# Graph in blocks of 125 tokens, 16-bit one-hot matrices, degrees as columns, three hop buffers, g through DRAM

## The edit

Graph indices are split by blocks of 125 tokens instead of 128 (ten equal blocks), with two chunks a bucket instead of three. In `project_and_count` the slot values and the iota are 16-bit and every value is repeated four times along the innermost dimension; both one-hot matrices are 16-bit, a comparison covers five blocks (1,280 elements), and ScalarE makes the 32-bit copy for the sparse weight, where it made a 16-bit copy for the counts before. GpSimd's products and bias addition go to VectorE. The sparse weight has 9 x 9 blocks of 125 in place of 8 x 8 of 128 and is kept in rows, so `serve` reads plain slices of it and waits for one unit at a time in its first chunk. The sort's comparison is 16-bit in the same way. `graph_layer` computes degrees straight into a column, has three buffers for the high and low parts, leaves out the update and the clearing ahead of the first hop, and stores g to DRAM (`scratch_x2`), from where `route` loads it. `move` is one transfer in two pieces, 112 and 13 rows.

```diff
 TC = 10
 LAST = N - (TC - 1) * P
+TP = N // TC
 EPS = 1e-5
 EP, EK = 125, 160
 NBUCK = TC * TC
-HOME = 3
+WB = -(-D // TP)
+EVEN = TP // 16 * 16
+HOME = 2
 NST = HOME * NBUCK
 NOV = 160
 NCH = NST + NOV
-assert E // P < NOV and EP * EK == E and EK < 256 and NOV < 256
+assert E // P < NOV and EP * EK == E and EK < 256 and NOV < 256 and TC * TP == N and TP <= P
...
+def nodes(c):
+    return slice(c * TP, (c + 1) * TP)
+def move(e, out, in_, sem):
+    e.dma_start(out[0:EVEN], in_[0:EVEN]).then_inc(sem, 16)
+    return e.dma_start(out[EVEN:TP], in_[EVEN:TP]).then_inc(sem, 16)
...
-    SLOTS, Q, GW, HC, RING = 4, TC // 2, 2, 2 * HOME, 3
+    SLOTS, HB, HOT, PAIR = 4, TC // 2, 3, 2
+    UN = HB * HOME
...
-        iot = p.sb("iot", [P, P])
-        hs, hdb = p.sb("hs", [P, RING, HC, P], BF16), p.sb("hdb", [P, RING, HC, P], BF16)
-        hd, ws = p.sb("hd", [P, RING, HC, P], F32R), p.sb("ws", [P, RING, HC, 2, P], F32R)
-        wacc = p.sb("wacc", [P, 2, D])
+        iot = p.sb("iot", [P, P], BF16)
+        hs, hd = p.sb("hs", [P, HOT, UN, P], BF16), p.sb("hd", [P, HOT, UN, P], BF16)
+        hr, ws = p.sb("hr", [P, PAIR, UN, TP], F32R), p.sb("ws", [P, PAIR, UN, 2, TP], F32R)
+        wacc = p.sb("wacc", [P, 2, WB * TP])
...
-            def count(n):
-                g, b, r = groups[n], n % 2, n % RING
-                e.wait_ge(*cast[g])
+            def count(sub):
+                i, h, f = sub
+                g, n = (i, h), nth[sub]
+                b, r = n % 2, turn[g] % HOT
+                if f == 0:
+                    e.wait_ge(*target[g])
                 if n >= 2:
-                    e.wait_ge(*noted[groups[n - 2]])
-                for d in range(GW):
+                    e.wait_ge(*noted[subs[n - 2]])
+                for d in range(blocks(*sub, TC)):
                     for c in range(HOME):
-                        u = d * HOME + c
-                        m = e.matmul(pc[b][:, d], hs[:, r, u], hdb[:, r, u], start=c == 0, stop=c == HOME - 1)
+                        u = (f + d) * HOME + c
+                        m = e.matmul(pc[b][0:TP, d, 0:TP], hs[:, r, u, 0:TP], hd[:, r, u, 0:TP],
+                                     start=c == 0, stop=c == HOME - 1)
                 m.then_inc(counted.sem)
-                if g in scaled.value:
-                    e.wait_ge(*scaled[g])
-                    e.wait_ge(*scaled_pl[g])
-                    before = [h for h in weighed if turn[h] < n and turn[h] % 2 == b]
-                    if before:
-                        e.wait_ge(*added[before[-1]])
-                    for d in range(GW):
+                if sub in wth:
+                    n, r = wth[sub], kept[g] % PAIR
+                    if f == 0:
+                        e.wait_ge(*cast[g])
+                        e.wait_ge(*scaled_low[g])
+                        e.wait_ge(*scaled[g])
+                    if n >= 2:
+                        e.wait_ge(*added[weighed[n - 2]])
+                    for d in range(blocks(*sub, WB)):
                         for c in range(HOME):
-                            u = d * HOME + c
-                            m = e.matmul(flat(pw[b][:, d]), hd[:, r, u], flat(ws[:, r, u]),
+                            u = (f + d) * HOME + c
+                            m = e.matmul(cell(n % 2)[:, d].rearrange("p a n -> p (a n)"), hr[:, r, u], flat(ws[:, r, u]),
                                          start=c == 0, stop=c == HOME - 1)
                     m.then_inc(ended.sem)
...
-                q = 0
+                at_ = {k: [] for k in U}
+                for f, k in zip([sub for sub in subs if sub[0] == c], (1, 2, 3, 5, 6, 7) if c else (5, 5, 6, 6, 7, 7)):
+                    at_[k].append(f)
...
+            def make_real(g):
+                n = kept[g]
+                if n >= PAIR:
+                    e.wait_ge(*ended[last_weighed(weighty[n - PAIR])])
                 e.wait_ge(*target[g])
-                e.activation(flat(hdb[:, r]), flat(hd[:, r]).bitcast(F32), ACT.Copy).then_inc(cast.sem)
-                if g in scaled.value:
-                    for u in range(HOME):
-                        c = cut(*g).start + u
-                        a = e.activation(ws[:, r, u, 0], hs[:, r, u], ACT.Copy, scale=whi[:, c:c + 1].bitcast(F32))
+                e.activation(hr[:, n % PAIR], hd[:, turn[g] % HOT, :, 0:TP], ACT.Copy).then_inc(cast.sem)
+            def scale(g, from_, to):
+                n = kept[g]
+                for u in range(from_, to):
+                    c = first(g) + u
+                    a = e.activation(ws[:, n % PAIR, u, 0], hs[:, turn[g] % HOT, u, 0:TP], ACT.Copy,
+                                     scale=whi[:, c:c + 1].bitcast(F32))
+                if to == UN:
                     a.then_inc(scaled.sem)
...
+            def note(sub):
+                i, h, f = sub
+                nb = blocks(*sub, TC)
+                e.wait_ge(*counted[sub])
+                e.activation(c16[0:TP, h * HB + f:h * HB + f + nb, nodes(i)], pc[nth[sub] % 2][0:TP, 0:nb, 0:TP],
                              ACT.Copy).then_inc(noted.sem)
...
+            for n, (i, h) in enumerate(groups):
+                if h == 0 and i + 1 < TC:
+                    split_at(i + 1)
+                g = groups[n + 1] if n + 1 < len(groups) and groups[n + 1] in kept else None
+                if g:
+                    make_real(g)
+                note((i, h, 0))
+                if g:
+                    scale(g, 0, UN // 2)
+                note((i, h, 2))
+                if g:
+                    scale(g, UN // 2, UN)
+                note((i, h, 4))
...
             def hot(n):
-                i, q = groups[n]
-                r = n % RING
-                if n >= RING:
-                    g = groups[n - RING]
-                    e.wait_ge(*(ended if g in ended.value else counted)[g])
-                col = iot[:].unsqueeze(1).broadcast_to([P, HC, P])
-                e.tensor_tensor(hs[:, r], wide(slots[:, cut(i, q), 0], HC), col, ALU.is_equal).then_inc(source.sem)
-                e.tensor_tensor(hd[:, r], wide(slots[:, cut(i, q), 1], HC), col, ALU.is_equal).then_inc(target.sem)
-
-            def add(n):
-                i, q = groups[n]
-                if (i, q) in added.value:
-                    e.wait_ge(*ended[i, q])
-                    if q == 0 and i >= 2:
+                g = groups[n]
+                if n >= HOT:
+                    e.wait_ge(*counted[last_sub(groups[n - HOT])])
+                    if groups[n - HOT] in kept:
+                        e.wait_ge(*scaled[groups[n - HOT]])
+                by4 = lambda t: t.rearrange("p u (k f) -> p u k f", f=4)
+                col = by4(iot[:].unsqueeze(1).broadcast_to([P, UN, P]))
+                for t4, t, sem in ((s4, hs, source), (d4, hd, target)):
+                    val = t4[:, first(g):first(g) + UN].unsqueeze(2).broadcast_to([P, UN, P // 4, 4])
+                    e.tensor_tensor(by4(t[:, n % HOT]), col, val, ALU.is_equal).then_inc(sem.sem)
+            def low(n):
+                g = groups[n]
+                if g in kept:
+                    k = kept[g]
+                    if k >= PAIR:
+                        e.wait_ge(*ended[last_weighed(weighty[k - PAIR])])
+                    e.wait_ge(*source[g])
+                    e.tensor_tensor(ws[:, k % PAIR, :, 1], hs[:, n % HOT, :, 0:TP],
+                                    wlo[:, first(g):first(g) + UN].unsqueeze(2).broadcast_to([P, UN, TP]),
+                                    ALU.mult).then_inc(scaled_low.sem)
...
+            def rebase(c):
+                t = xr[0:rows_of(c), c % 3]
+                e.wait_ge(*x_in[c % 3][c])
+                e.tensor_tensor(t, t, bias[0:rows_of(c)], ALU.add).then_inc(based.sem)
...
-            e.tensor_tensor(hot[:], key[:].unsqueeze(1).broadcast_to([EP, NBUCK, EK]),
-                            iob[0:EP, :].unsqueeze(2).broadcast_to([EP, NBUCK, EK]), ALU.is_equal)
+            by4 = lambda t: t.rearrange("p b (k f) -> p b k f", f=4)
+            e.tensor_tensor(by4(hot[:]), by4(keyb[:].unsqueeze(1).broadcast_to([EP, NBUCK, EK])),
+                            iob[0:EP].unsqueeze(2).broadcast_to([EP, NBUCK, EK // 4, 4]), ALU.is_equal)
...
-    HOPS, HALF = 4, TC // 2
-    HWID = (HALF * P, N - HALF * P)
+    HOPS, HALF, RING = 4, TC // 2, 3
+    HWID = (HALF * TP, HALF * TP)
...
+            e.dma_start(flat(gw[:]), dram["gate_w"][0:1].broadcast_to([P, 2 * NH])).then_inc(gld.sem, 16)
             for c in T:
-                e.dma_start(g[0:rows_of(c), c], dram["x1"][tokens(c)]).then_inc(x1s.sem, 16)
+                move(e, g[:, c], dram["x1"][nodes(c)], x1s.sem)
...
+            for c in T:
+                if c == 0:
+                    e.wait_ge(*rest_out[HOPS - 1, 1])
+                elif c == HALF:
+                    e.wait_ge(*last_out["g"])
+                move(e, dram["x2"][nodes(c)], g[:, c], stored.sem)
+            e.wait_ge(*stored[TC - 1])
...
-            for t in range(NT):
```

(157 more changed lines are left out.)

220 lines of the change are left out of this document (105 added, 115 removed).

## The computation

```python
# layer 0, four hops over the graph (width 512)
deg  = segment_sum(ones, col); dis = max(deg, 1) ** -0.5
x1   = layernorm(x) @ W1 + b1; g = x1
for kk in range(4):
    alpha = tanh(g[col] @ gw[:512] + g[row] @ gw[512:] + gb)
    g = g + segment_sum((dis[row] * dis[col])[:, None] * alpha * g[row], col)
x = x + concat([x1, g]) + attention0(layernorm(x))
x = x + experts(layernorm(x))
# layer 1, a sparse 1024 x 1024 weight from the same edge list
W = zeros(1024, 1024).at[row, col].add(nnz_weight)
x = x + layernorm(x) @ W.T + bias + attention1(...)
x = x + gated_mlp(layernorm(x))
```

## Baseline

| what | us |
|---|---|
| median of 3 runs (lowest, highest) | 2742.0 (2729.34, 2742.49) |
| the profiled execution: its time, its span | 2722.21, 2719.7 |
| TensorE matmul busy over the span | 2289.7 (84%) |
| VectorE busy over the span | 1697.5 (62%) |
| ScalarE, GpSimd busy over the span | 1011.2 (37%), 389.3 (14%) |
| four hops, 905 to 1230 us: TensorE, VectorE, ScalarE busy | 299.99, 228.38, 138.59 |

### Profiler output for the unedited kernel

The page is one execution under the profiler, slowest core; times in us unless marked ns, Lnnn a source line. Parts: engine busy times, 40 slices in busy tenths (PEclk is TensorE's granted clock), DMA queues, the critical chain, the costliest instruction groups (busy, mean ns, idle before and its releaser), DMA issues. The chain is left out here.

```text
span 2719.7 us, 33920 instructions
## 1 busy us (share of the span) xinstructions
PE 2289.7 (84%) x12790; PEld 2013.6 (74%) x12790; DVE 1697.5 (62%) x2675; ACT 1011.2 (37%) x1551; POOL 389.3 (14%) x332
## 2 busy tenths in 40 slices
PE   0689999994885799996289999994979999979898
PEld 0669999993664677775268888883759999977697
DVE  8865656657886777666179999995653333335422
ACT  0612322323442444441078888884112222222120
POOL 0257760003772000000200000001100000000000
PEclk9899999996998899995589999996999999999999
DMA  0252211103232000006555455514421111124314
GB/s 18 75 162 51 62 39 42 62 12 135 95 106 89 8 9 1 8 1 206 224 192 184 156 179 192 180 49 178 147 101 59 36 59 46 36 75 148 108 71 128
DMA packets 100987, 253.41 MB, mean 93 GB/s; under 512 B 16507, under 2 KB 43506, under 8 KB 100822
## 3 DMA queue, kind: packets, MB, share of 16 engines
q1 hardware_dynamic: 90006, 230.24, 24.2%
q0 software_dynamic: 10816, 20.99, 2.8%
HBM read 289.28 MB, written 81.27 MB: 136 GB/s over the span
## 5 line engine op out<-in xcount | busy, mean ns | idle before, releaser
L1955 DVE TENSOR_TENSOR ex_wl<-ex_raw,ex_wh 128x1024 fp32r<-128x1024 f32 x324 | 375.9, 1220 | 59.2 <-ACT ex_wh L2022 58.5
L2022 ACT ACTIVATE ex_wh<-ex_raw 128x1024 fp32r<-128x1024 f32 x324 | 329.4, 1059 | 94.4 <-DMA ex_raw<-in_experts 58.6
L953 POOL DMA_INDIRECT scratch_slots<-pay,idx x160 | 198.5, 1241 | 60.3 <-issue 60.3
L1284 DVE TENSOR_TENSOR m_kvf<-m_bank,m_bkv 128x256 f32<-128x256 f32 (+1 forms) x160 | 67.8, 424 | 222.2 <-PE m_bank L1189 222.0
L1437 PE MATMUL gl_bank<-gl_gh,gl_al 128*128 128x512 f32 (+3 forms) x400 | 166.6, 416 | 29.8 <-DVE gl_al L1599 29.8
L1189 PE MATMUL m_bank<-m_w_lo,xh 128*128 128x256 f32 (+1 forms) x1280 | 178.3, 281 | 0.0
L1189 PE MATMUL m_bank<-m_w_hi,xl 128*128 128x256 f32 (+1 forms) x1280 | 177.0, 280 | 0.0
L1189 PE MATMUL m_bank<-m_w_hi,xh 128*128 128x256 f32 (+1 forms) x1280 | 177.0, 281 | 0.0
L1189 PEld LDWEIGHTS m_bank<-m_w_lo,xh 128*128 128x128 f32 (+1 forms) x1280 | 163.9, 186 | 0.1
L1438 PE MATMUL gl_bank<-gl_gl,gl_ah 128*128 128x512 f32 (+3 forms) x400 | 162.7, 407 | 0.0
L1189 PEld LDWEIGHTS m_bank<-m_w_hi,xl 128*128 128x128 f32 (+1 forms) x1280 | 162.3, 186 | 0.0
(11 more groups left out here) (398 smaller groups left out, 5462.7 us busy)
## 6 DMA issues: line engine op xcount, KB each, us to landing
ex_raw<-in_experts SPq DMA_DIRECT2D x324, 512.0 KB
m_w_raw<-in_qkv SPq DMA_DIRECT2D x48, 512.0 KB
ex_xr<-scratch_seats SPq DMA_DIRECT2D x27, 512.0 KB, 3.5
scratch_served<-ex_y SPq DMA_DIRECT2D x27, 512.0 KB, 2.6
scratch_at<-m_ats SPq DMA_DIRECT2D x48, 209.0 KB, 1.9
o_ar<-scratch_at SPq DMA_DIRECT2D x18, 512.0 KB
o_xr<-scratch_res SPq DMA_DIRECT2D x18, 512.0 KB
scratch_res<-o_xr SPq DMA_DIRECT2D x18, 512.0 KB
```

The costliest lines, as they stand in the source:

```text
L953: e.indirect_dma_start(dram["slot_rows"], bass.IndirectOffsetOnAxis(idx[:, k:k + 1].bitcast(U32), 0), pay[:, k, :], None).then_inc(scat.se ...
L1284: e.tensor_tensor(f, bank[KVB + s % 3][0:r, 0:W2], bkv[0:r], ALU.add)
L1955: return e.tensor_tensor(wl[:, n % RING], raw[:, unit[1]], wh[:, n % RING].bitcast(F32), ALU.subtract)
L2022: e.activation(wh[:, n % RING], raw[:, unit[1]], ACT.Copy).then_inc(high.sem)
```

## Timing with the edit

Change in run time: -2.6%.

The changed kernel takes 2665.47 us (median of 4 runs, 2658.79 to 2681.22) against 2742.24 us of the kernel before (4 runs, 2729.34 to 2747.13). The ratio is 0.9735, with a 95% interval of 0.9679 to 0.9792.

A forecast was written before the change was run, and what follows sets the result against it. No engine alone limited the projection stretch; TensorE was to become its limit. Minus 32 us there, minus 7 in the sort and minus 2 in hops and routing sum to minus 41: 2742 to about 2700 us, range 2672 to 2728.

The forecast's parts named there:

- VectorE gives 136 us to one-hots, 16-bit operands may pass at twice the rate: Graph work beside the output projection: 40 comparisons of 1,280 16-bit elements at 0.75 us, 30 us instead of 136.
- The stretch of 196 us becomes about 164, minus 32 us: Output projection with graph work: TensorE becomes the limit, some 14 us fewer matmuls, 10 to 15 us of stalls left.
- the saving of TensorE's time: Projection stretch: count matmuls fall from 300 to 200, weighted ones from 192 to 162, some 14 us.
- VectorE takes over from GpSimd and still ends near 126 us: Projection stretch: VectorE takes the low-part products and bias addition, some 36 us, and ends near 126 us busy.
- stay near 120 us: Projection stretch: ScalarE's time was to stay near 120 us, so that TensorE becomes the limit.
- The sort: Sort's comparison, 16.8 us alone on the path: 8 us saved at twice the rate, less 1 us; minus 7 us.
- Hops and routing: Earlier first product, three buffers, storing the last half of g and second routing load: together minus 2 us.
- The first product of the hops: Ahead of the hops: row copy, degree chain and 2.65 us of clears go, so it starts some 6 us earlier.
- the store of g: End of the hops: storing the last half of g, ten issues then landing, adds about 8 us.
- Three buffers: Hops: the 1,200 products stay as they are, and perhaps 5 us of gaps are saved.
- the second load in the routing: Routing: a second load adds 1 us.
- The other side: Graph work: a block over 256 edges starts the overflow loop, some 76 us, giving about 2810 us; chance of slower 0.05.

## Afterwards

### Why the prediction was wrong

**The main cause.** The kernel got 76.8 us faster, and in the traces 62.7 us lie in one stage, the output projection with graph work beside it: 227.7 to 165.0 us. The largest part that a run shows by itself is that a bucket has two chunks of edges in place of three. With that alone in the kernel before, the stage took 188.8 us, 38.9 us less: TensorE was busy 22.7 us less and idle some 16 us less. The other 23.8 us come from how the rest is arranged: putting the old order of the stage's start back into the changed kernel cost 5.3 us, putting 32-bit comparisons back cost 5.2 us, and putting GpSimd's work back cost 0.8 us, each by one trace. Some 12 to 13 us of them (23.8 less these three, if they add up) weren't isolated. The changed kernel makes one-hots in groups of five blocks and not of two, and its count products read them straight from VectorE, where they read ScalarE's casts before; the two weren't separated by a run. One rival is open: neither 16-bit comparisons nor VectorE without GpSimd beside it was tried with three chunks. Fewer chunks also took 33.2 us of VectorE's busy time away, so a VectorE relieved in another way might have brought a part of the same 38.9 us.

**"VectorE gives 136 us to one-hots, 16-bit operands may pass at twice the rate": right as a rate, not shown as a cause.** A comparison of 1,280 elements takes 0.82 us (0.75 were forecast), against 1.48 us with 32-bit operands. The Trainium skill, VectorE: DVE Perf Modes, section "The perf-mode tier table (the rule you actually need)", gives an operation on two tensors in SBUF twice the rate with 16-bit operands and a single rate with 32-bit ones. Here the factor is 1.8, and 2.0 in the sort (16.83 to 8.49 us), so the trace agrees. The 1.28 to 1.48 us for 768 elements, from which the prediction priced the old comparisons, were means of two kinds: 65 of 100 took about 0.95 us, and the others stood behind GpSimd's work. With the old 32-bit comparisons in the changed kernel the stage took only 5.2 us more: VectorE was busy 144 of 170 us and TensorE waited about 8 us. The prediction put the saving of VectorE's time first and the fewer chunks in half a sentence; once there are two chunks, the rate is worth little.

**"The stretch of 196 us becomes about 164, minus 32 us": the term that was mis-sized, by half.** The stage gave 62.7 us. Three things were too small. The stretch began at 664 us and so left out the start, with the 14.1 us of waiting for the first cast one-hots that the same prediction had named. The stalls that were left were put at 10 to 15 us and measured 4.5 us. And the saving of TensorE's time was put at 14 us, for fewer count and weighted products, and measured 20.9 us. Those products themselves were busy only 5.6 us less (26.08 to 21.80 and 32.12 to 30.79); the rest is 3.5 us of the unchanged products and 11.9 us of overlap between groups that no longer stop. That TensorE would become the limit was right: it is busy 137 of 144 us behind the start.

**"VectorE takes over from GpSimd and still ends near 126 us": right that it costs nothing, the figure by luck.** VectorE's busy time in the stage was 119.5 us. The forecast gave no reason, and its own figures (163 less 136, plus 30, plus 36) make 93 and not 126 us. ScalarE, which was to "stay near 120 us", had been busy 88.9 us in that stretch, and 99.1 us in the whole stage, which became 108.2. With GpSimd's products back, the comparisons took 1.68 to 1.81 us in the mean in place of 0.82, and VectorE's busy time came out nearly the same, 121.6 us: what it gave away it lost to the neighbour. The Trainium skill, SBUF — State Buffer, section "SBUF: two separate sides", says that VectorE, in an operation with two SBUF inputs, and a GpSimd operation that reads SBUF take turns at one shared port pair, each for a whole instruction. The trace agrees with that: 22 of 40 comparisons took 0.81 to 0.83 us, and each of the other 18 began during a GpSimd operation and ended about 0.68 us after it.

**The sort: right.** Minus 7 us were forecast; the comparison gave 8.3 us, and the stretch up to attention is 9.3 us shorter.

**Hops and routing: two of four parts near, their sum wrong in sign.** The first product of the hops came 5.7 us earlier after the stage's start (6 forecast) and the store of g cost 6.4 us (8 forecast). Three buffers saved 1.4 us where 5 were forecast: TensorE's waits for the low parts, which end with VectorE, went from 29.8 to 27.4 us only. And the second load in the routing was put at 1 us, while the routing grew by 6.2 us: VectorE waits 27.7 us for loads of g, where it had waited 15.0 us for the residual. Together these stages lost 5.5 us, where 2 were to be gained.

**The other side, a bucket over 256 edges that starts the overflow loop.** The fullest bucket has 248 edges, and the loop didn't run; its price wasn't measured.

### What to carry to other kernels

When a stage has two engines busy to the same share, look for work that all engines lose at once (here a third of the chunks, made possible by a block size that levels the buckets, with 38.9 us less in the stage) before the rate of one engine (5.2 us once the chunks were fewer). Sum a stage from its first instruction to the next stage's first, so that waits at its start are in the sum. Where a producer works just in time, a change of order in one queue can merely move a wait: with ScalarE emptying the count bank first, 16.9 us of TensorE's waits went away and the stage got 3.1 us shorter. A mean duration can hide two kinds, so look at the shortest and the longest too. A transfer through DRAM should be priced at both ends, the store's landing and each reader's wait.

### What the runs showed of the hardware

- GpSimd's work beside VectorE raised the mean of a 16-bit comparison of 1,280 elements from 0.82 to 1.68 and 1.81 us, and of a 32-bit one from 1.48 to 1.97 and 2.40 us. The comparisons are of two kinds: 22 of 40 (16-bit) and 23 of 40 (32-bit) took as long as without GpSimd, and the others began during a GpSimd operation and ended after it, with 2.2 to 3.0 us and 2.3 to 3.7 us.
- Two kernels with two chunks a bucket and identical instructions ahead of the projection, on different chips, reached it 13 us apart (first product at 638.5 and 651.5 us). In the attention ahead of it 7.9 and 19.7 us of ScalarE's idle time are put down to issue and not to another engine, and 30.2 us in the trace of the changed kernel; why is open.
